# ScalarE's order inside a head: squares and rounded half before the PSUM copy of the context

**Profile.** The page is one execution under the profiler, slowest core; times in us unless marked ns, Lnnn a source line. Parts: engine busy times, 40 slices in busy tenths (PEclk is TensorE's granted clock), DMA queues, the critical chain, the costliest instruction groups (busy, mean ns, idle before and its releaser), DMA issues. The chain is left out here.

```text
span 1969.8 us, 28534 instructions
## 1 busy us (share of the span) xinstructions
PE 1875.5 (95%) x11384; PEld 1474.7 (75%) x11432; DVE 1654.8 (84%) x1919; ACT 949.6 (48%) x1227; POOL 872.0 (44%) x645
## 2 busy tenths in 40 slices
PE   6999999999999999999966997999999999999998
PEld 5988888898888888898854665666777766666773
DVE  5889988999888888898789798899888888898843
ACT  5555556555555655555503542444455444444440
POOL 3888788787889889999930000000000000000000
PEclk9999999999999999999978998999999999999999
DMA  6665556677665665767558312221222121221112
GB/s 236 217 208 169 179 163 202 218 274 245 221 209 174 215 208 175 237 189 220 166 202 312 123 39 75 76 75 54 65 76 76 65 68 51 75 76 44 54 43 75
DMA packets 163749, 287.95 MB, mean 146 GB/s; under 512 B 105952, under 2 KB 105952, under 8 KB 155424
## 3 DMA queue, kind: packets, MB, share of 16 engines
q1 hardware_dynamic: 163616, 286.12, 44.2%
HBM read 218.91 MB, written 42.53 MB: 133 GB/s over the span
## 5 line engine op out<-in xcount | busy, mean ns | idle before, releaser
L328 PE MATMUL y_ps<-kk_hi,slab 128*128 128x352 f32 (+6 forms) x3328 | 892.7, 352 | 28.9 <-DMA slab<-taps_scratch 18.1
L328 PEld LDWEIGHTS y_ps<-kk_hi,slab 128*128 128x128 f32 x3328 | 596.7, 190 | 98.1 <-issue 29.8
L328 PE MATMUL y_ps<-kk_lo,slab 128*128 128x512 f32 (+6 forms) x1664 | 582.3, 350 | 0.0
L985 PE MATMUL acc_ps<-w_T,arena 128*128 128x512 bf16 x2000 | 439.5, 379 | 2.5
L970 PE MATMUL l_ps<-f_xq_T,w_T 128*128 128x256 bf16 x3584 | 398.3, 274 | 15.4 <-ACT arena L1031 10.7
L970 PEld LDWEIGHTS l_ps<-f_xq_T,w_T 128*128 128x128 bf16 x3584 | 352.6, 98 | 61.9 <-ACT arena L1031 11.2
L985 PEld LDWEIGHTS acc_ps<-w_T,arena 128*128 128x128 bf16 x2048 | 200.4, 98 | 238.5
L328 PEld LDWEIGHTS y_ps<-kk_lo,slab 128*128 128x128 f32 x1664 | 315.8, 190 | 34.6
L765 POOL TENSOR_TENSOR terms<-terms 128x768 f32<-128x768 f32 x127 | 334.5, 2634 | 10.0
L1031 ACT ACTIVATE arena<-l_ps,f_b 128x256 bf16<-128x256 f32 x512 | 213.4, 474 | 252.3 <-PE l_ps L970 247.4
L1280 POOL TENSOR_TENSOR f_rstd<-f_var_eps,f_neg_half 128x1 f32<-128x1 f32 x28 | 15.4, 549 | 697.7 <-DVE f_var_eps L1090 697.7
(11 more groups left out here) (130 smaller groups left out, 1880.8 us busy)
## 6 DMA issues: line engine op xcount, KB each, us to landing
slab<-taps_scratch SPq DMA_DIRECT2D x128, 512.0 KB, 4.9
arena<-in_w_m SPq DMA_DIRECT2D x32, 1024.0 KB, 6.2
arena<-x_scratch SPq DMA_DIRECT2D x60, 512.0 KB, 3.8
k_ext<-in_ctx_e SPq DMA_DIRECT2D x64, 384.0 KB, 3.4
arena<-in_w SPq DMA_DIRECT2D x18, 1024.0 KB, 6.5
x_tile<-in_x_t SPq DMA_DIRECT2D x32, 512.0 KB, 4.9
out_t<-arena SPq DMA_DIRECT2D x32, 512.0 KB, 2.6
x_scratch<-x SPq DMA_DIRECT2D x31, 512.0 KB, 3.3
```

The costliest lines, as they stand in the source:

```text
L328: mm = nc.tensor.matmul(y_ps[:, y_base + begin:y_base + end], slab[s][:, half, d * P:(d + 1) * P], kk_part[s][:, begin - d * PAIR:end - d ...
L985: mm = nc.tensor.matmul(acc_ps[s][:, c * 512:(c + 1) * 512], hidden[g % 2][:, k, s * P:(s + 1) * P], w2_T[:, k, c * 512:(c + 1) * 512], st ...
```

**Starting point.**

| | before |
|---|---|
| time, median of 3 | 1971.43 us (1970.66 to 1972.78) |
| the profiled execution: time, span | 1971.53 us, 1969.8 us |
| TensorE busy | 1875.5 us, 95% |
| VectorE busy | 1654.8 us, 84% |
| ScalarE busy | 949.6 us, 48% |
| GpSimd busy | 872.0 us, 44% (nearly all in the mixer) |
| mean granted TensorE clock | 0.983 |

**Computes.**

```python
# _L0_xattn_ref(k=ctx, v=ctx, q=layernorm(x), ...): 64 heads of 8 rows, 8 batches, L = 1024
kv = jnp.einsum('bhil,bhjl->bijhl', k_, v_)                 # k_ and v_ are both the context
y = jnp.fft.irfft(jnp.fft.rfft(kv, n=2*L) * jnp.fft.rfft(ssm_kernel, n=2*L), n=2*L)[..., :L]
out = y + kv * D[None, None, None, :, None]
out = jnp.einsum('bijhl,bhil->bjhl', out, q_)
x = x + jnp.tanh(g_xattn[0]) * out                         # the mixer
x = x + jnp.tanh(g_ffn[0]) * _L0_ffn_ref(_layernorm(x))     # quantised 1024 -> 4096 -> 1024
```

**Patch.** In iteration h of ScalarE's loop over heads, `copy_k(h + 2)` is issued behind `squares(h + 1)` and `high_half(h + 1)` instead of ahead of them. No function, no wait and no tile changes.

```diff
             for h in range(heads):
                 t = h // TILE_HEADS
-                if h + 2 < heads:
-                    copy_k(h + 2)
                 if h + 1 < heads:
                     squares(h + 1)
                     high_half(h + 1)
+                if h + 2 < heads:
+                    copy_k(h + 2)
                 if t + 1 < tiles:
                     if h % TILE_HEADS == 0:
                         ln_apply(t + 1)
```

**After the run.** About level: a run takes 0.23% less time than it did.

| | before | after |
|---|---|---|
| time, median | 1970.64 us (10 runs) | 1966.58 us (1964.52 to 1968.21, 10 runs) |
| ratio to before | | 0.9977, 95% interval 0.9967 to 0.9987 |
| span of the profiled execution | 1969.8 us | 1964.9 us |
| VectorE waiting for the rounded half, 0 to 1190 us | 23.3 us | 6.8 us |
| VectorE's low half, mean | 2861 ns | 2899 ns |

The account below looks back on a forecast made before the run. TensorE, nearly always busy in the mixer, was taken as the bound, with only its gaps to win back: three gaps at 1.18 + 1.7 us (8.6 us) plus nearly 2 us, about 10 us, giving 1961.5 us, range 1956 to 1969.

Parts of the forecast that it names:

- TensorE's gaps are ended by VectorE's low half, which waits for the rounding: Mixer heads: TensorE waits for VectorE's low half, itself waiting for ScalarE's rounded half; 1.18 us come off a 2.16 us gap.
- the nine gaps of the convolution behind the start: Mixer, behind the start: TensorE loses 10.7 us in nine gaps whose releaser the profile does not name.
- the shorter ones: Mixer: the gaps among the nine shorter than the three of 2.16 us, forecast to give nearly 2 us.
- VectorE's 23.3 us of waits for the rounded half: VectorE's waits: 3.1 us fall to the unchanged first head, about 20 us should go, most hidden behind TensorE.
- each long gap also costs a stretch at half clock (1.2 instead of 2.4 GHz), about 1.7 us: Behind the 2.16 us gap: clock 0.57 over 4 us lost 1.7 us; a gap half as long may keep full clock.
- what is won in the middle of the mixer reaches the end: Mixer: gains at TensorE's gaps were summed straight into the kernel time, about 10 us, giving 1961.5 us.
- The sum: Mixer gaps: 3 x (1.18 + 1.7) = 8.6 us plus nearly 2 us from shorter ones, about 10 us.
- the copy beside the low half might slow it: VectorE's 64 low halves: 0.1 us more each, reaching TensorE in full, would give 1973 us; slower had chance 0.05.
- the rounding starts 1.18 us earlier, which covers either wait of 0.58 and 0.60 us: ScalarE, late heads: without copy and squares ahead, the rounded half comes 1.18 us earlier, covering VectorE's waits of 0.58 and 0.60 us.
- the later copy costs nothing on the path: ScalarE's context copy: not needed before the next head's pair products, so moving it back costs nothing.

**Why the gain came in the middle and then half of it went.**

**Main cause.** TensorE starts a head of the mixer when VectorE's low half (`kk_lo`, the products minus their rounded part) is there, and VectorE needs ScalarE's rounded half (`kk_hi`) for it. Putting the squares and the rounded half ahead of the copy of the context took VectorE's waits for the rounded half out of the path, and the changed kernel was 9.43 us ahead by the 35th of 64 heads. About 4.4 us of it were lost by the 46th, because TensorE, now earlier, ran into a second chain at two transposes of the mixed rows (`turn_ps`, line 359): the root of the variance on GpSimd, then the layer norm on ScalarE, then ScalarE's copy of the spread inverses (`keep_inverses`) out of the PSUM tile that the transposes overwrite. With that copy moved ahead of the layer norm the changed kernel took 1956.57 us instead of 1966.58 us, and with the same move the kernel before took 1967.42 us instead of 1970.78 us, the median of its runs in that series. So the change is worth 10.85 us where this chain is out of the way and 4.06 us where it is not.

**Step: TensorE's gaps are ended by VectorE's low half, which waits for the rounding.** Right. In the kernel before each of the nine gaps of the convolution behind the start ends 0.09 to 0.10 us after a low half does. Up to the 35th head three gaps of 2.15 to 2.16 us shrank to 1.00, 1.18 and 1.17 us, and a gap of 1.13 us went: 7.6 us became 3.35 us. The sizes were a little off: the three gave 3.12 us and not 3 x 1.18 us, and the shorter ones, those behind 570 us included, 3.67 us and not nearly 2. Of VectorE's 23.3 us of waits for the rounded half 16.5 us went, and not 20.

**Step: each long gap also costs a stretch at half clock (1.2 instead of 2.4 GHz), about 1.7 us.** Right for these three gaps. In the kernel before, the granted clock was 0.63, 0.57 and 0.66 over the 4 us behind them (at 174, 238 and 302 us), and 0.95 and 0.91 in the 4 us around the first gap and in the next 4 us behind the third, 5.1 us lost in all; behind the 1.18 us in place of the second it was 1.00. Gaps and clock make 4.25 + 5.1 = 9.35 us, and from the fourth to the 35th head the lead grew by 9.00 us, from 0.43 to 9.43 us. It is no rule, though: in the kernel before with the copy of the inverses moved, the first gap of 2.14 us had the full clock behind it.

**Step: what is won in the middle of the mixer reaches the end.** Wrong, and this is what failed: 10 us were forecast and 4.06 us measured. The sum took each gap at the low half as TensorE's only limit. The trace of the kernel before showed gaps of 1.97, 1.00 and 0.31 us at the transposes as well, and I left them out. A gap at a second kind of instruction says that another chain ends just as late; what TensorE wins ahead of it counts only as far as that chain moves along. Here it did not move the whole way, and the gaps became 3.04, 2.90 and 0.28 us. The two that had been 1.97 and 1.00 us now had a low clock behind them, which they had not before (0.60 over 4 us behind the first, 0.58 over 4 us behind the second): 2.97 us of gap and about 3.3 us of clock. Some 2.5 us came back, since short gaps of 0.50, 0.82, 0.93 and 0.29 us at the low halves behind 570 us went too. That would leave a lead of 5.7 us at the mixer's end; it was 6.45 us, and the 0.75 us between them are not accounted for. Behind the mixer the kernel after needed about 1.6 us more than the kernel before (960.6 against 959.0 us from the mixer's last transpose to the end). With the copy of the inverses moved in both kernels it was again 1.4 us more (960.6 against 959.2 us), so this part of the loss does not come from the two transposes. Its cause is open: in the second 50 us behind the mixer the granted clock was 0.93 against 0.97 in the first pair of kernels but 0.93 in both of the second.

**Why that chain did not move along with TensorE.** GpSimd's root of the variance ended 9.99 and 6.57 us earlier at the two places while TensorE came 11.08 and 8.45 us earlier. The low half, no longer waiting, started at 576.01 us ahead of GpSimd's last sum, which then took 3.06 us instead of 0.88 us, and the root stands behind that sum. At the second place the sum took 3.07 us against 0.89 us. The root itself was stretched less than before (1.52 and 2.59 us instead of 2.87 us), so sum and root together took 0.85 and 1.91 us longer, where the lag was 1.09 and 1.88 us. With the root issued ahead of the sums in the changed kernel it ran in 0.55 us, both gaps vanished and the kernel took 1955.79 us, with ScalarE's queue unchanged. So the chain is broken by an earlier root as well as by an earlier copy of the inverses. That the stretched sum made up the lag is read from the traces; no run removed the stretch by itself.

The Trainium skill, "SBUF — State Buffer", section "SBUF: two separate sides", says that a VectorE instruction with two SBUF inputs and a GpSimd instruction that reads SBUF contend for one pair of ports under an exclusive lock: whichever starts first keeps it for its whole instruction and the other blocks. The low half has two SBUF inputs. The trace agrees in the main: GpSimd's sum that began behind the low half ended at 580.58 us, after the low half's 579.86 us; and that low half had itself begun at 576.01 us beside an earlier sum that ended at 577.44 us, 1.43 us later, and took 3.85 us, 1.30 us more than the shortest one of 2.55 us.

**Step: the copy beside the low half might slow it.** I gave 0.1 us on each of 64 low halves as the way to a slower kernel. The mean rose by 0.04 us, from 2861 to 2899 ns, though with the copy between squares and rounding it was 2788 ns. Over 64 heads 0.04 us would be 2.4 us at most, and low halves ended a gap of TensorE in four heads only (nine before), so this did not turn the result.

**Step: the rounding starts 1.18 us earlier, which covers either wait of 0.58 and 0.60 us.** Right, with more than was needed. In the head behind whose low half TensorE had waited 2.16 us at 238 us, it had started 1.27 us after the end of the pair products and now started 0.08 us after it. With the copy of the context between squares and rounding, which brings the rounding only some 0.65 us forward, the three gaps were 1.00, 1.17 and 1.17 us and the time was 1964.88 us, not to be told apart from the changed kernel's 1966.58 us. That the later copy costs nothing on the path held too: VectorE's waits for it were 0.3 us in all, 0.6 us before.

**What to carry to other kernels.**

Before adding up the gaps that a change removes from the bounding engine, list all kinds of its gaps in the stretch behind it: each instruction at which it waits names a chain with no slack, and the gain shrinks at the first that does not move all the way with it. Where two orders on an off-path engine seem to be worth little, test them with any second chain out of the way: the same reordering was worth 4 us with it and nearly 11 us without. In an in-order queue, what frees a buffer for the bounding engine belongs ahead of work that waits on a slower engine.

**What the runs showed of the hardware.**

- The clock does not follow a gap's length alone. With the copy of the inverses moved in the kernel before, the first of three gaps, 2.14 us at 173 us, was followed by the full clock (1.00 over 172 to 176 us), while one of the same 2.14 us at 237 us was followed by 0.72 over 236 to 242 us. In the kernel before, a gap of 2.16 us at 174 us was followed by a granted clock of 0.63 over 4 us:

```profile
174.00:178.00 4.00, 4.00 (x17) 4.00 (x18) 3.93 (x7) 4.00 (x6) 3.42 (x3) 0.63 1.05 283
```

- A GpSimd instruction on one column is not short when VectorE's low half runs: in the kernel before, the root of 128 x 1 took 0.55 us alone (at 618.66 us) and 2.87 us beside it (at 589.19 us).
